# Last convolution pass finished in the upper partitions, one preparation loop for both images, border memsets and ten constant matmuls

## The chip, the cores and the metric

One Trainium2 chip; the kernel runs on one of its cores. A core has TensorE (matmuls; PE in the profile, PEld its weight loads), VectorE (DVE), ScalarE (ACT), GpSimd (POOL) and SyncE (SP, which only issues DMAs here). They run their own instruction streams and meet through semaphores. The metric is device time in microseconds, lower is better.

## The reference

Four blocks follow one another on an image pair x of shape (2, 64, 48, 48), all in float32:

```
x = gamma * local_attention(x, 7x7 window) + x
res = x; three times: res = gelu(conv3x3(softmax(q k) v) + bc);  x = x + res     # q, k, v = prelu(conv1x1(res))
x = x + channel_attention(layernorm(x));  x = x + w_out . gelu(depthwise3x3(w_in . layernorm(x)))
xh, z = split(x . W_in);  xh = silu(causal_conv2(xh));  dt_low, B, C = split(xh . W_x)
dt = softplus(dt_low . W_dt + b_dt);  h = exp(dt * A) * h + dt * B * xh;  y = (h . C + xh * D) * silu(z)
x = silu(group_norm(y . W_out)) + x                                              # tokens scanned in order
```

## The kernel before

An image has N = 2304 pixels, cut into six chunks of 384 (`NCH`, `CH`). The 128 partitions hold the 64 channels of image 0 below and of image 1 above (the tile `stream`, which is also the residual). Five functions stand one behind another, each with its own block of instruction streams and a barrier at its end; a barrier ends only when every engine has finished its stream. The order within a stream is that of the Python code: there is no scheduler. Work of different kinds is interleaved by step numbers (`JOBS`, `ended`).

`full_attention` makes six passes (three rounds, two images; `PASSES`). The 3x3 convolution of a pass is split in high and low halves: a chunk's nine matmuls leave two partial results, in partitions 0-63 and 64-127 of one PSUM bank. ScalarE copies the upper to `tmp` (line 974), VectorE adds it to the lower into `y[0:64]` (line 1105), ScalarE runs GELU over the whole image when all six chunks are there (`gelu`, line 995), and SyncE copies `y[0:64]` to `y[64:128]` by DMA (line 1146). The last pass belongs to image 1, so its residual add (line 1135) works on partitions 64-127 and waits for that copy. At the start GpSimd clears both padded attention tiles whole (line 1216).

`feed_forward` first runs the second `LayerNorm` (its matmuls with a matrix of ones give mean and variance; then ScalarE and VectorE finish without TensorE). GpSimd clears the padded hidden tile `hid` whole (line 1450) while VectorE builds six diagonal tap matrices `diag` (line 1570) ahead of its part of the norm. Then four tiles (two images, two halves of the 256 hidden channels) pass through: `expand` (64-row projection, line 1481), the 3x3 depthwise taps shared out between TensorE (`taps`, line 1491), ScalarE, VectorE and GpSimd (lines 1459 to 1467), GELU, and `contract` (line 1502) with a residual add on VectorE (line 1578). The contraction of image 0 runs inside tile 2, that of image 1 behind tile 3. It uses two PSUM banks in turn.

`mamba` prepares the scan (one block), scans (a second block) and ends with a group norm. The preparation projects `xh` for both images (line 1661), convolves it on VectorE, then takes image 0 and after it image 1: Silu (line 1697), six z projections, six B/C projections (line 1676, `wbc`), six dt projections of 4 rows (line 1684, `wdt`), and for softplus Exp (line 1713) and Ln (line 1715) on ScalarE and five passes over 128x2304 on VectorE (lines 1744 to 1754). ScalarE loads a table of functions whenever Silu, Exp and Ln follow one another. In the scan VectorE and GpSimd work side by side (lines 1883 and 1913).

"Constant matmuls" are already there ahead of attention: products of `ident` and a tile into a bank that nobody reads (line 760).

## Time and profile before

| | us |
|---|---|
| median of three timed runs (lowest to highest) | 1767.3 (1764.55 to 1768.41) |
| the profiled execution, its span | 1764.17, 1762.4 |
| TensorE busy, mean granted clock | 1521.5, 0.908 |
| VectorE, ScalarE, GpSimd busy | 1272.6, 1029.8, 1004.5 |

The stages lie one behind another: attention ends at 1151.7, channel attention at 1210.8, feed-forward at 1338.6, the preparation at 1429.5, the scan at about 1740. Times in the rows are from the span's start. A row of a timeline gives start, duration, engine, line, operation, and in brackets how long the engine idled before and which engine's result ended that. A granted clock of 1.00 is 2.4 GHz, 0.50 is 1.2 GHz. A float32 matmul shows as two records.

### The profile page before, as it was taken

Reading aid. Unit: us, or ns where it says so; the run is one execution under the profiler, and the core shown is the slowest. Engines: PE = TensorE matmul, PEld = TensorE weight load, DVE = VectorE, ACT = ScalarE, POOL = GpSimd, SP = SyncE. Lnnn points to the kernel's source line nnn. Section 1 sums busy time; section 2 is a strip of 40 time slices with the busy share of each in tenths; the row PEclk is TensorE's granted clock in tenths of the full one; section 3 lists DMA queues with packets and bytes.
Section 4 is the critical chain, followed back from the end, with each engine's and each line's share of the span. In section 5 each row is a group of like instructions: output and inputs, shape, how many; then the busy total and the mean of one; then the engine's idle time right before and its main releaser. Section 6 shows DMA issues by size and latency. Waiting matters only on the chain. (4 is left out here: it accounts for less than half of the span.)

```text
span 1762.4 us, 22180 instructions
## 1 busy us (share of the span) xinstructions
PE 1521.5 (86%) x7236; PEld 1186.4 (67%) x7236; DVE 1272.6 (72%) x1922; ACT 1029.8 (58%) x1590; POOL 1004.5 (57%) x770
## 2 busy tenths in 40 slices
PE   6999999989999998999899989866997747777776
PEld 4886788978888898889788988743443224444542
DVE  5886778768767776777677768345574579989985
ACT  2335667667776776666667767521643655545554
POOL 5114688569748865875687567401692025655552
PEclk9999999989998998999899989978896659989898
DMA  2100000000000000000000000000000000000000
GB/s 58 30 0 1 1 1 1 1 14 1 1 15 1 1 1 14 1 1 1 14 1 1 1 14 1 1 14 0 1 0 1 1 0 1 0 1 1 0 1 27
DMA packets 7878, 9.85 MB, mean 6 GB/s; under 512 B 6224, under 2 KB 6496, under 8 KB 7264
## 3 DMA queue, kind: packets, MB, share of 16 engines
q1 hardware_dynamic: 7504, 7.01, 2.0%
q10 hardware_dynamic: 272, 1.55, 0.3%
q8 instruction: 54, 0.88, 0.2%
q14 instruction: 48, 0.39, 0.1%
HBM read 2.33 MB, written 1.18 MB: 2 GB/s over the span
## 5 line engine op out<-in xcount | busy, mean ns | idle before, releaser
L1163 POOL TENSOR_TENSOR hsum<-hsum,hi 128x768 f32<-128x768 f32 x252 | 463.1, 1838 | 113.1 <-ACT hi L948 80.9
L1074 DVE TENSOR_TENSOR lo<-PS,hi 128x768 fp32r<-128x768 f32 x324 | 308.4, 952 | 125.9 <-ACT hi L948 124.1
L1059 DVE TENSOR_REDUCE kmx<-PS 128x1 f32<-128x512 f32 (+1 forms) x540 | 331.7, 631 | 35.6 <-PE PS L778 31.9
L938 ACT ACTIVATE PS<-PS 128x768 f32<-128x768 f32 x324 | 258.6, 798 | 74.1 <-PE PS L805 74.1
L948 ACT CAST hi<-PS 128x768 fp32r<-128x768 f32 x324 | 259.1, 800 | 10.0
L804 PE MATMUL PS<-q_hl,k_hh 128*128 128x384 f32 x648 | 237.6, 367 | 27.6 <-DVE lo L1074 26.3
L1913 POOL TENSOR_TENSOR hc<-h,cs 128x768 f32<-128x768 f32 x96 | 175.3, 1826 | 130.4 <-DVE h L1874 127.8
L821 PE MATMUL PS<-hi,vw 128*128 128x384 f32 x648 | 226.3, 349 | 0.0
L822 PE MATMUL PS<-lo,vw 128*128 128x384 f32 x648 | 226.0, 349 | 0.0
L805 PE MATMUL PS<-q_hm,k_l 65*128 65x384 f32 x648 | 225.8, 348 | 0.0
L778 PE MATMUL PS<-k_hh,q_hl 128*128 128x512 f32 (+1 forms) x540 | 217.9, 404 | 3.1 <-DVE full L1113 2.3
L1874 DVE TENSOR_TENSOR_SCAN h<-PS,last,dbx 128x768 f32<-128x768 f32 x96 | 174.3, 1816 | 8.0 <-ACT PS L1839 6.7
L1807 PE MATMUL PS<-hc,ident 128*128 128x384 f32 x384 | 152.3, 523 | 12.5 <-DVE yt L1879 10.8
L804 PEld LDWEIGHTS PS<-q_hl,k_hh 128*128 128x128 f32 x648 | 128.5, 198 | 49.2 <-DVE lo L1074 40.0
L1839 ACT ACTIVATE PS<-dt,amat 128x768 f32<-128x768 f32 x96 | 87.0, 906 | 91.7 <-DVE h L1874 91.7
L822 PEld LDWEIGHTS PS<-lo,vw 128*128 128x128 f32 x648 | 127.5, 197 | 9.0
L1789 PE MATMUL PS<-bc,hot_r 128*128 128x384 f32 x192 | 63.6, 416 | 79.1 <-DVE dbx L1863 59.5
L805 PEld LDWEIGHTS PS<-q_hm,k_l 65*128 65x128 f32 x648 | 128.5, 198 | 3.5
L821 PEld LDWEIGHTS PS<-hi,vw 128*128 128x128 f32 x648 | 128.3, 198 | 0.2 <-DVE lo L1074 0.2
L1163 POOL TENSOR_TENSOR hsum<-hi 128x768 f32<-128x768 f32 x36 | 65.4, 1816 | 100.0 <-ACT hi L948 80.0
L778 PEld LDWEIGHTS PS<-k_hh,q_hl 128*128 128x128 f32 x540 | 106.3, 197 | 23.4 <-DVE full L1113 10.8
L1807 PEld LDWEIGHTS PS<-hc,ident 128*128 128x128 f32 x384 | 77.4, 206 | 44.9 <-issue 19.1
(326 smaller groups left out, 2778.2 us busy)
## 6 DMA issues: line engine op xcount, KB each, us to landing
y<-y SPq DMA_DIRECT2D x6, 576.0 KB, 4.4
stream<-in_x ACTq DMA_DIRECT2D x1, 1152.0 KB
out<-res SPq DMA_DIRECT2D x3, 384.0 KB, 2.3
q<-qk_h SPq DMA_DIRECT2D x8, 45.6 KB
q<-qk_l SPq DMA_DIRECT2D x8, 45.6 KB
nat_conv<-in_L_conv_wc SPq DMA_DIRECT2D x2, 144.0 KB
k<-qk_h ACTq DMA_DIRECT2D x4, 45.6 KB
k<-qk_l ACTq DMA_DIRECT2D x4, 45.6 KB
```

What stands on the lines that cost most here:

```text
L778: pe.matmul(PS[:, bank(("key", g, j)), 0:at.stop - at.start], q_hl[b][:, q], k_hh[b][:, at], start=True, stop=True).then_inc(S["kmm"], 1)
L804: pe.matmul(o, k_hh[b][:, t], q_hl[b][:, chunk(c)], start=True, stop=False)
L805: mm = pe.matmul(o, k_l1[b][:, t], q_hm[:, g % 2, :], start=False, stop=True)
L821: pe.matmul(PS[:, BANK_O, 0:CH], vt[b][:, at:at + P], hi[:, n % NHI, h, :], start=first, stop=last)
L822: mm = pe.matmul(PS[:, BANK_O + 1, 0:CH], vt[b][:, at + C:at + C + P], lo[:, n % NLO, h, :], start=first, stop=last)
L938: act.activation(ps, ps, ACT.Exp).then_inc(S["pos"], 1)
L948: act.copy(hi[:, n % NHI, :, :], PS[:, BANK_S[n % 2]:BANK_S[n % 2] + 2, 0:CH]).then_inc(S["hi"], 1)
L1059: dve.tensor_reduce(kmx[:, g % 2, t, w:w + 1], PS[:, bank(("key", g, j)), 0:min(512, N - 512 * w)], AX.X, ALU.max).then_inc(S["kred"], 1)
L1074: dve.tensor_tensor(lo[:, n % NLO, :, :], PS[:, BANK_S[n % 2]:BANK_S[n % 2] + 2, 0:CH], hi[:, n % NHI, :, :].bitcast(F32), ALU.subtract).t ...
L1163: pool.tensor_tensor(hsum[:, g % 2], before, hi[:, n % NHI].bitcast(F32), ALU.add).then_inc(S["acc"], 1)
L1807: mm = pe.matmul(PS[:, BANK_Y + j, 0:CH], ident[:], hc[:, s % NB, j * CH:(j + 1) * CH], start=(s == 0), stop=(s == DS - 1))
L1913: pool.tensor_tensor(hc[:, s % NB, :], h[:, s % NB, :], cs[:, s % NB, :], ALU.mult).then_inc(s_hc, 1)
```

## The change

The convolution of the last pass puts its sum in partitions 64-127 (`halves`), where its residual add needs it; GELU and residual add go by chunks (first three chunks together), and the sixth DMA copy is gone. The clearing of the padded tiles is cut to their borders. Six constant matmuls stand behind layer norm 2, four behind the last contraction. The contraction of image 1 moves into tile 3 as far as the data allow. The preparation of the scan takes both images in one loop over 12 chunks, Exp of both and Ln of both behind it; one product `dtx` of image 0 goes from VectorE to GpSimd. In the last part of the diff the two loops over `len(TS) + 1` are TensorE's and ScalarE's, and the last hunk is VectorE's.

```diff
+HOLD_LN, HOLD_END = 6, 4
+SOON = 3
...
+        LAST = [("conv", PASSES - 1, c) for c in range(SOON, NCH)]
+        def halves(p):
+            low, high = slice(0, C), slice(C, P)
+            return (high, low) if p == PASSES - 1 else (low, high)
...
-                        act.copy(tmp[:, n % 2, :], PS[C:P, bank(j), 0:CH]).then_inc(S["ctmp"], 1)
+                        own, other = halves(p)
+                        act.copy(tmp[own, n % 2, :], PS[other, bank(j), 0:CH]).then_inc(S["ctmp"], 1)
...
+                def last_gelu(a, b):
+                    at = slice(a * CH, b * CH)
+                    act.wait_ge(S["ycp"], NCH * (PASSES - 1) + b)
+                    act.activation(y[C:P, at], y[C:P, at], ACT.Gelu, bias=T["bc"][C:P]).then_inc(S["lgelu"], 1)
...
                     if ended(i, 0) is not None:
                         sums(ended(i, 0))
+                    if ended(i, 0) == GROUPS - 1:
+                        last_gelu(0, SOON)
...
-                gelu(PASSES - 1)
+                for c in range(SOON, NCH):
+                    if c + 1 < NCH:
+                        side(("conv", PASSES - 1, c + 1))
+                    last_gelu(c, c + 1)
...
-                dve.wait_ge(S["ydup"], 16 * PASSES)
-                dve.tensor_tensor(stream[last, :], stream[last, :], y[last, :], ALU.add)
+                last_add(0, SOON, 1)
+                for c in range(SOON, NCH):
+                    if c + 1 < NCH:
+                        side(("conv", PASSES - 1, c + 1))
+                    last_add(c, c + 1, c + 2 - SOON)
...
-                for p in range(PASSES):
+                for p in range(PASSES - 1):
                     sp.wait_ge(S["gelu"], p + 1)
                     sp.dma_start(y[C:P, :], y[0:C, :]).then_inc(S["ydup"], 16)
...
-                    pool.memset(att[b][:].bitcast(F32), 0.0)
+                    for edge in (0, A1 - 1):
+                        pool.memset(att[b][:, edge, :].bitcast(F32), 0.0)
+                        pool.memset(att[b][:, 1:A1 - 1, edge:edge + 1].bitcast(F32), 0.0)
...
-                pool.memset(hid[:], 0.0).then_inc(S["zero"], 1)
+                for edge in (0, A1 - 1):
+                    pool.memset(hid[:, :, edge, :], 0.0).then_inc(S["zero"], 1)
+                    pool.memset(hid[:, :, 1:A1 - 1, edge:edge + 1], 0.0).then_inc(S["zero"], 1)
...
                 ln.pe(pe)
+                for _ in range(HOLD_LN):
+                    pe.matmul(PS[:, 7, :], ident[:], stream[:, 0:512], start=True, stop=True)
...
-                for c in range(NCH):
+                        if i == 3 and c >= 3:
+                            contract(1, c - 3)
+                for c in range(NCH - 3, NCH):
                     contract(1, c)
+                for _ in range(HOLD_END):
+                    pe.matmul(PS[:, 7, :], ident[:], act_h[:, 0, 0:512], start=True, stop=True)
...
-                for c in range(NCH):
+                        if i == 3 and c >= 4:
+                            add(1, c - 4)
+                for c in range(NCH - 4, NCH):
                     add(1, c)
...
+                    pool.wait_ge(S["dt"], 1)
+                    pool.tensor_tensor(dtx[:, 0, :], dt[:, 0, :], xc[:, 0, :], ALU.mult).then_inc(S["dtx"], 1)
...
+                    for n in range(len(TS) + 1):
+                        if n < len(TS):
+                            b, c = TS[n]
                             project(n, 1, "z_mm", "sz", 2)
-                        for n in image:
-                            at = chunk(TS[n][1])
                             pe.wait_ge(S["xc"], b + 1)
...
+                            pe.matmul(PS[:, 4 + n % 2, 0:CH], T["wbc"][:], xc[:, b, chunk(c)], start=True, stop=True
                                       ).then_inc(S["bc_mm"], 1)
...
+                        if n >= 1:
+                            m = n - 1
+                            b, c = TS[m]
+                            pe.wait_ge(S["dl"], m + 1)
...
+                            pe.matmul(PS[:, m % 2, 0:CH], T["wdt"][:], dl[:, b, chunk(c)], start=True, stop=True
                                       ).then_inc(S["dt_mm"], 1)
...
+                    for n in range(len(TS) + 1):
+                        if n % NCH == 0 and n < len(TS):
+                            b = n // NCH
+                            act.wait_ge(S["conv2"], b + 1)
+                            act.activation(xc[:, b, :], conv[:, b, :], ACT.Silu).then_inc(S["xc"], 1)
+                        if n < len(TS):
...
                             act.activation(sz[:, b, chunk(c)], PS[:, 2 + n % 2, 0:CH], ACT.Silu).then_inc(S["sz"], 1)
...
                             act.copy(dl[:, b, chunk(c)], PS[DL:DL + DTR, 4 + n % 2, 0:CH]).then_inc(S["dl"], 1)
...
+                        if n >= 1:
...
+                            act.activation(pre[:, b, chunk(c)], PS[:, m % 2, 0:CH], ACT.Identity, bias=T["bdt"][:]
                                            ).then_inc(S["pre"], 1)
+                            act.activation(mag[:, b, chunk(c)], PS[:, m % 2, 0:CH], ACT.Abs, bias=T["bdt"][:]
                                            ).then_inc(S["abs"], 1)
+                    for b in range(B):
                         act.wait_ge(S["abs"], (b + 1) * NCH)
                         act.activation(e[:, b, :], mag[:, b, :], ACT.Exp, scale=-1.0).then_inc(S["exp"], 1)
+                    for b in range(B):
                         act.wait_ge(S["exp"], b + 1)
                         act.activation(lg[:, b, :], e[:, b, :], ACT.Ln, bias=1.0).then_inc(S["ln"], 1)
...
+                        if b == B - 1:
+                            dve.wait_ge(S["dt"], b + 1)
+                            dve.tensor_tensor(dtx[:, b, :], dt[:, b, :], xc[:, b, :], ALU.mult).then_inc(S["dtx"], 1)
```

Three places where the order of the streams changes. First ScalarE at the end of attention, before (`tmp` receives the partial result of a convolution chunk, `osum` the attention sums, `attn` the transposed attention output):

```order
L974 COPY tmp<-PS 64x384 x2
L954 COPY osum<-PS 128x768
L963 CAST attn<-PS 64x8x48
L974 COPY tmp<-PS 64x384 x3
L995 ACT_TABLE_LOAD
L995 ACTIVATE y<-y,bc 64x2304
```

ScalarE in the same place, after:

```order
L983 COPY tmp<-PS 64x384 x2
L962 COPY osum<-PS 128x768
L1005 ACT_TABLE_LOAD
L1005 ACTIVATE y<-y,bc 64x1152
L971 CAST attn<-PS 64x8x48
L983 COPY tmp<-PS 64x384 x2
L1005 ACTIVATE y<-y,bc 64x384
L983 COPY tmp<-PS 64x384
L1005 ACTIVATE y<-y,bc 64x384 x2
```

The table load and the GELU of the first three chunks now stand ahead of the cast to `attn`; the other GELUs stand between and behind the last copies.

Second TensorE, from the last tile of feed-forward into the preparation, before (`hid,diag` are taps, `act_h,wout` contractions of two matmuls each, `stream,win` projections):

```order
L1502 MATMUL PS<-act_h,wout 64x384 x2
L1491 MATMUL PS<-hid,diag 128x384 x18
L1502 MATMUL PS<-act_h,wout 64x384 x12
L1447 UNCONDITIONAL_BRANCH
L1654 UNCONDITIONAL_BRANCH
L1661 MATMUL PS<-stream,win 128x384 x18
L1676 MATMUL PS<-xc,wbc 128x384 x6
L1684 MATMUL PS<-dl,wdt 128x384 x6
```

TensorE in the same place, after:

```order
L1526 MATMUL PS<-hid,diag 128x384 x3
L1537 MATMUL PS<-act_h,wout 64x384 x2
L1526 MATMUL PS<-hid,diag 128x384 x3
L1537 MATMUL PS<-act_h,wout 64x384 x8
L1558 MATMUL PS<-act_h,ident 128x512 x4
L1478 UNCONDITIONAL_BRANCH
L1697 UNCONDITIONAL_BRANCH
L1704 MATMUL PS<-stream,win 128x384 x13
L1717 MATMUL PS<-xc,wbc 128x384
L1704 MATMUL PS<-stream,win 128x384
L1717 MATMUL PS<-xc,wbc 128x384
L1727 MATMUL PS<-dl,wdt 128x384
```

Three contractions moved between the taps of the last three chunks, three stay behind them, four constant matmuls (`act_h,ident`) close the stage; in the preparation the three kinds of projection alternate by chunk.

Third VectorE at the end of the preparation, before (each image had these five passes, behind its own B/C chunks):

```order
L1744 TENSOR_SCALAR xh<-e 128x2304
L1747 TENSOR_TENSOR e<-e,xh 128x2304
L1748 SCALAR_TENSOR_TENSOR conv<-conv,dtx 128x2304
L1752 TENSOR_TENSOR dt<-conv,e 128x2304
L1754 TENSOR_TENSOR dtx<-dt,xc 128x2304
```

VectorE in the same place, after:

```order
L1792 TENSOR_SCALAR xh<-e 128x2304 x2
L1796 TENSOR_TENSOR e<-e,xh 128x2304
L1798 SCALAR_TENSOR_TENSOR conv<-conv,dtx 128x2304
L1802 TENSOR_TENSOR dt<-conv,e 128x2304
L1796 TENSOR_TENSOR e<-e,xh 128x2304
L1798 SCALAR_TENSOR_TENSOR conv<-conv,dtx 128x2304
L1802 TENSOR_TENSOR dt<-conv,e 128x2304
L1805 TENSOR_TENSOR dtx<-dt,xc 128x2304
```

Both images' passes now stand together behind all chunks, and the first image's `dtx` is no longer VectorE's.

## Rows read from the trace of the kernel before

**Rows 1.** Busy time and granted clock (PEclk) by stage: feed-forward, preparation of the scan.
```profile
core 0: us, PE busy (x) PEld busy (x) DVE busy (x) ACT busy (x) POOL busy (x), PEclk, DMA share, GB/s
1211.70:1339.40 127.70, 106.28 (x264) 47.24 (x264) 83.10 (x135) 56.32 (x111) 83.53 (x74) 0.88 0.00 0
1339.40:1429.80 90.40, 55.54 (x96) 23.14 (x96) 48.71 (x41) 51.02 (x75) 4.22 (x6) 0.59 0.00 0
```

**Rows 2.** Timeline of all engines, end of attention and start of layer norm 1.
```profile
start us, us, engine line op out<-in xcount [idle before <-releaser]
...
1141.16 0.55 DVE L1105 TENSOR_TENSOR y<-PS,tmp 64x384 f32<-64x384 f32 x1 [1.08 <-ACT tmp L974]
...
1142.44 2.21 ACT L995 ACTIVATE y<-y,bc 64x2304 f32<-64x2304 f32 x1
1144.68 0.46 SPq L1146 DMA_DIRECT2D y<-y  x1
1149.13 2.56 DVE L1135 TENSOR_TENSOR stream<-stream,y 64x2304 f32<-64x2304 f32 x1 [7.42 <-DMA y<-y]
...
1152.66 0.98 PE L1265 MATMUL PS<-stream,ones 128*128 128x384 f32 x1 [12.05 <-PEq L122]
```

**Rows 3.** Timeline, start of feed-forward: GpSimd's memset, VectorE's first subtraction.
```profile
1211.72 6.35 POOL L1450 MEMSET hid<- 128x7500 f32 x1 [84.02 <-POOLq L122]
...
1218.92 0.54 DVE L1278 TENSOR_TENSOR xcf<-stream,PS 128x384 f32<-128x384 f32 x1
```

**Rows 4.** Instructions that write the tile diag (duration min/median/max in ns, starts).
```profile
L1570 DVE TENSOR_SCALAR diag<-ident,wdw x6: 268/274/6382, 1211.8 to 1218.7; 128x128 f32<-128x128 f32 x6
```

**Rows 5.** Timelines of TensorE, ScalarE and VectorE, preparation of the scan.
```profile
1339.44 1.52 PE L1661 MATMUL PS<-stream,win 64*128 64x384 f32 x4 [1.47 <-PEq L122]
...
1341.33 13.20 PE L1661 MATMUL PS<-stream,win 64*128 64x384 f32 x24 [0.37 <-ACT xh L1693]
...
1342.45 0.48 ACT L1693 COPY xh<-PS 128x384 f32<-128x384 f32 x1 [0.80 <-PE PS L1661]
...
1355.42 2.13 ACT L1697 ACTIVATE xc<-conv 128x2304 f32<-128x2304 f32 x1
...
1411.65 0.57 ACT L1710 ACTIVATE xh<-PS,bdt 128x384 f32<-128x384 f32 x1
1412.24 1.28 ACT L1713 ACT_TABLE_LOAD   x1
...
1426.92 2.56 DVE L1754 TENSOR_TENSOR dtx<-dt,xc 128x2304 f32<-128x2304 f32 x1
```

**Rows 6.** Windows: TensorE idle after attention; in layer norm 1; in layer norm 2.
```profile
1140.60:1143.90 3.30, 0.01 (x1) 0.00 (x0) 0.55 (x1) 3.22 (x3) 0.00 (x0) 1.00 0.00 0
1152.60:1157.40 4.80, 4.74 (x8) 2.41 (x8) 1.69 (x4) 1.04 (x2) 0.00 (x0) 0.50 0.00 0
1219.40:1222.40 3.00, 2.89 (x5) 1.63 (x6) 1.08 (x3) 1.51 (x3) 0.00 (x0) 0.50 0.00 0
```

**Rows 7.** Timelines of TensorE: constant matmuls ahead of attention; first projection of feed-forward.
```profile
140.50 7.10 PE L760 MATMUL PS<-stream,ident 128*128 128x512 f32 x16 [0.97 <-PEq L122]
...
1234.39 2.90 PE L1481 MATMUL PS<-xnf,win 64*128 64x384 f32 x4 [5.79 <-ACT xnf L1305]
```

**Rows 8.** Windows with 64-row projections: feed-forward, then around the preparation's start.
```profile
1233.00:1244.40 11.40, 9.56 (x14) 4.19 (x14) 2.85 (x6) 7.01 (x14) 0.59 (x1) 0.50 0.00 1
1335.20:1341.90 6.70, 4.86 (x15) 2.06 (x14) 3.12 (x5) 2.25 (x4) 2.17 (x5) 1.00 0.01 2
1342.00:1354.00 12.00, 12.00 (x23) 5.89 (x21) 6.80 (x4) 4.70 (x10) 1.92 (x1) 0.50 0.00 1
```

**Rows 9.** Timeline of VectorE, end of feed-forward.
```profile
1328.87 0.57 DVE L1594 TENSOR_TENSOR PS<-PS,part 128x384 f32<-128x384 f32 x1 [1.10 <-POOL part L1467]
...
1338.00 0.56 DVE L1578 TENSOR_TENSOR stream<-stream,PS 64x384 f32<-64x384 f32 x1 [0.73 <-PE PS L1502]
```

**Rows 10.** Line 1883 (ns, min/median/max), and its first one beside GpSimd's multiply.
```profile
L1883 DVE TENSOR_TENSOR sz<-sz,yt x6: 957/1760/1770, 1494.7 to 1738.8; 128x768 f32<-128x768 f32 x6
...
1493.84 1.81 POOL L1913 TENSOR_TENSOR hc<-h,cs 128x768 f32<-128x768 f32 x1 [1.01 <-DVE h L1874]
...
1494.70 1.76 DVE L1883 TENSOR_TENSOR sz<-sz,yt 128x768 f32<-128x768 f32 x1
```

More of the change, by code:

```diff
@@ L668, in full_attention @@
         full = sb("full", [P, 2, CH])
-        tmp = sb("tmp1", [C, 2, CH])
+        tmp = sb("tmp1", [P, 2, CH])
         fold = sb("fold", [P, C + 1])
@@ L1104, in side @@
                                 dve.wait_ge(S["res"], 1)
-                        dve.tensor_tensor(y[0:C, chunk(c)], PS[0:C, bank(j), 0:CH], tmp[:, n % 2, :], ALU.add
+                        own, _ = halves(p)
+                        dve.tensor_tensor(y[own, chunk(c)], PS[own, bank(j), 0:CH], tmp[own, n % 2, :], ALU.add
                                           ).then_inc(S["ycp"], 1)
@@ L1122, in _ @@
                     for j in JOBS.get(i - 1, []):
-                        side(j)
+                        if j not in LAST[1:]:
+                            side(j)
                     if ended(i, 2) is not None:
@@ L1523, in _ @@
                 ln.act(act)
-                act.wait_ge(S["zero"], 1)
+                act.wait_ge(S["zero"], 4)
                 def copy(i, c):
@@ L1665, in _ @@
                         project(n, 0, "xh_mm", "xh", 0)
-                    for b in range(B):
-                        image = range(b * NCH, (b + 1) * NCH)
-                        for n in image:
+                    for n in range(len(TS) + 1):
+                        if n < len(TS):
+                            b, c = TS[n]
                             project(n, 1, "z_mm", "sz", 2)
-                        for n in image:
-                            at = chunk(TS[n][1])
                             pe.wait_ge(S["xc"], b + 1)
@@ L1693, in _ @@
                         act.copy(xh[:, b, 1 + c * CH:1 + (c + 1) * CH], PS[:, n % 2, 0:CH]).then_inc(S["xh"], 1)
-                    for b in range(B):
-                        image = [(b * NCH + c, c) for c in range(NCH)]
-                        act.wait_ge(S["conv2"], b + 1)
-                        act.activation(xc[:, b, :], conv[:, b, :], ACT.Silu).then_inc(S["xc"], 1)
-                        for n, c in image:
+                    for n in range(len(TS) + 1):
[4 more added lines that the diff above has]
+                        if n < len(TS):
+                            b, c = TS[n]
@@ L1699, in _ @@
                             act.wait_ge(S["z_mm"], n + 1)
                             act.activation(sz[:, b, chunk(c)], PS[:, 2 + n % 2, 0:CH], ACT.Silu).then_inc(S["sz"], 1)
-                        for n, c in image:
                             act.wait_ge(S["bc_mm"], n + 1)
                             act.copy(dl[:, b, chunk(c)], PS[DL:DL + DTR, 4 + n % 2, 0:CH]).then_inc(S["dl"], 1)
-                        act.wait_ge(S["xc"], b + 1)
-                        for n, c in image:
-                            act.wait_ge(S["dt_mm"], n + 1)
-                            act.activation(pre[:, b, chunk(c)], PS[:, n % 2, 0:CH], ACT.Identity, bias=T["bdt"][:]
+                        if n >= 1:
+                            m = n - 1
+                            b, c = TS[m]
+                            act.wait_ge(S["xc"], b + 1)
+                            act.wait_ge(S["dt_mm"], m + 1)
+                            act.activation(pre[:, b, chunk(c)], PS[:, m % 2, 0:CH], ACT.Identity, bias=T["bdt"][:]
@@ L1741, in _ @@
                                               ).then_inc(S["bc"], 1)
+                    for b in range(B):
                         dve.wait_ge(S["exp"], b + 1)
                         dve.tensor_scalar(mag[:, b, :], e[:, b, :], 1.0, 1.0, ALU.add, ALU.subtract).then_inc(S["d"], 1)
+                    for b in range(B):
                         dve.wait_ge(S["d"], b + 1)
```

22 lines of the change are left out of this document (10 added, 12 removed).

## The prediction, made before the change was run

> **What bounds the kernel now.** I read four views in this order. First the table of busy times by stage: in the feed-forward stage and in the scan's preparation no engine is saturated, and in the preparation the granted TensorE clock averages 0.59 [rows 1]. So both stages are chains of waits. Then the timeline at each place that the diff touches, to see which wait ends last there; the windows for the granted clock (1.00 is 2.4 GHz, 0.50 is 1.2 GHz); and the groups by line for the price of one instruction. Nothing in the chain of work that ended last is edited, and the scan ahead of it is only shifted.
>
> At the end of attention all engines wait for one relay: last add of the convolution, GELU over the whole image, a copy from partitions 0-63 to 64-127 by DMA, residual add; TensorE is idle 12.05 us [rows 2]. At the start of feed-forward VectorE writes six diagonal matrices that take 268 to 274 ns, but one took 6382 ns, and it ended with GpSimd's 6.35 us memset, at 1218.1 [rows 3, 4]. In the preparation ScalarE waits 0.80 for each 384-column projection and copies it in 0.48: TensorE delivers one in 1.28 us, at half clock [rows 5].
>
> **The change part by part.** The sum is against the profiled execution, 1764.17 us (span 1762.4).
>
> *1. Last convolution pass in the upper partitions.* The result is built where it is needed, so the DMA and its wait go, and GELU and add work by chunks. The first three chunks' GELU (table load included) comes behind the copy of the output sums, where ScalarE then waits for TensorE's transposes anyway; only the cast to the attention tile is queued behind it. What stays behind the last convolution add (1141.16 + 0.55 = 1141.71) is one 384-column GELU, about 0.5, and one add of 0.55: 1142.8. Before, the residual add ended at 1149.13 + 2.56 = 1151.69 [rows 2]. **-8.8** (-8.2 if the chunked adds queue worse on VectorE, -9 at best). SP loses one DMA with nothing queued behind it.
>
> The next stage then finds TensorE idle about 3 us instead of 12. The clock was still 1.00 in the 3.3 us after the last convolution matmul, and 0.50 for the first 4.8 us of the layer norm, whose eight records (four of its chunks) would take half as long at full clock [rows 6]. Bounds 0 and -2.4; I take the middle, **-1.2**.
>
> *2. Border memsets.* On `hid` 594 of 7500 columns are written, in four instructions: about 0.5 us by the old rate, 1 us with their starts. The six diagonal writes then need 6 x 0.27 = 1.6 us and the first layer-norm subtraction comes near 1214.0 instead of 1218.92 [rows 3, 4]: **-4.9** (-5.4 without any blocking, -4.2 if each small memset blocks one write). TensorE's pause shortens too; the clock was 0.50 just after the old pause [rows 6]. Bounds 0 and -1.9 (three chunks at 0.64 instead of 1.28), value **-1.0**. On the attention tiles two memsets shrink as well; the first user of those tiles is a cast behind a whole group of attention, which hides them: I cost it at 0, and at most their old length could matter if that cover were gone.
>
> Here the SBUF page of the Trainium skill (SBUF — State Buffer, Who interferes with whom) agrees with the row's length: a one-input VectorE operation that uses both ports and a GpSimd operation exclude each other for a whole instruction.
>
> *3. Six constant matmuls behind the second layer norm.* Eight such matmuls (16 records) took 7.1 us at full clock, so six take 5.1 to 5.3, inside an idle stretch of 5.79 [rows 7]: no delay, 0.5 us to spare. What they buy: the first projections at full clock. But the third waits for ScalarE, which first writes all normalised chunks, and 64-row projections alone are weak food for the clock: over 11.4 us of them it stayed 0.50 [rows 8]. At most four projections gain 0.64 each; bounds 0 and -2.6, value **-0.9**. GpSimd's 24 chunks follow one another from there (VectorE waits 1.10 for its last one [rows 9]), so this shift reaches the end of the stage.
>
> *4. Contraction of the second image inside the last tile, and four constant matmuls.* Before, four contractions lay behind the last depthwise add, 1328.87 + 0.57 = 1329.44; the last residual add came 0.73 + 0.56 = 1.29 after the one ahead of it, one contraction at full clock, and ended at 1338.56 [rows 9]. Now the third can start when the first one's residual add, put behind the 23rd chunk, frees its bank; three remain behind 1330, 3 x 1.28 = 3.84 us at full clock, and 3.4 us of constant matmuls. TensorE still pauses ahead of them, and the old four took about 8 us for 4 x 1.28 of work, some 5 of them at half clock; I let as much run so again: 1330 + 5.1 + (7.25 - 2.55) = 1339.8, and the stage's end waits for it. Against 1338.56: **+1.2** (-1.2 at full clock throughout, +2.5 if the clock rises one contraction later). Without the constants this edit would have gained over 2.
>
> *5. Clock over the twelve first projections of the scan's preparation.* Before, they began at full clock 1.47 us after the last contraction, waited 0.37 for ScalarE, lost the clock near 1341.9 and ran 12 us busy at 0.50 [rows 5, 8]. Now heavy matmuls stand 0.9 us ahead of them. If the clock holds, ten run at 0.64 instead of 1.28 from 1.9 us into the stage (1341.33 - 1339.44): the last copy lands at 1.9 + 6.4 + 0.5 = 8.8, and a table load of 1.28 later the Silu can start: 10.1 us in instead of 16.0 (1355.42). Bounds 0 and -5.8. No row shows such projections alone at full clock for long; the nearest, 2.5 us of them before the fall, speaks for the upper half. I judge it kept with 0.6 and take **-5.8**.
>
> *6. One loop for both images.* Per chunk TensorE now does z, B/C and dt projections in turn. Entered after an idle stretch it starts at half clock, with z on 64 rows and dt on 4 rows, whose activity has not raised it in any row here; so a round is 3 x 1.28 = 3.84. From the first Silu's end, 1355.42 + 2.13 = 1357.55 [rows 5]: 1.28 + 11 x 3.84 + 1.28, and 2.1 of waiting for the second image's Silu in the middle: 1404.5, last bias and Abs 1405.6. Before, that point was 1411.65 + 0.57 = 1412.22: three table loads and the gap between the images are gone. But then both images' tails come at once: load 1.28, two Exp of 2.12 (the Silu's 2.13), load 1.28, one Ln: 1414.5; then VectorE has 3 + 4 passes of 2.56 = 17.9: 1432.5, against 1426.92 + 2.56 = 1429.48 [rows 5]. **+3.0**. Before, the first image's passes lay beside ScalarE's next image.
>
> GpSimd takes over one product of 128x2304 (3 x 1.81 = 5.4 us by its 768-column multiply) beside VectorE's last four passes. In the scan a VectorE multiply with both inputs in SBUF takes 0.957 us, and 1.76 beside GpSimd: begun at 1494.70, it ended 0.81 after GpSimd's (1493.84 + 1.81 = 1495.65) [rows 10]. It waited for the whole instruction. So the 5.4 us add to the four passes, whoever goes first: **+5.4** (0 if they run together).
>
> The rule behind that row speaks against the edit: by the same page and section, VectorE with two SBUF inputs and GpSimd reading SBUF block each other fully. The trace agrees, 1760 against 957 ns. By the rule the product is exposed whole; without it this term is 0 and the sum 5.4 lower.
>
> Sum: -8.8 - 1.2 - 4.9 - 1.0 - 0.9 + 1.2 - 5.8 + 3.0 + 5.4 = -13.0, or 1751.2 on the profiled execution. The three timed runs lie 0.4 to 4.2 above that execution, their median 3.1; a timed run of the change should too: **1754**.
>
> **The rivals.**
> - *The first projections lose the clock as before* (term 5 is -0.4): 1754 + 5.4 = 1759.5. For it: 64 rows never raised the clock; against: they need only keep it. 0.25.
> - *The loop gets full clock.* B/C projections (128 rows) bring it up at the start, as they did for both images; the round falls from 3.84 to about 2.0. Up to the wait for the second Silu that saves 9 (1745); all the way 20 (1734). Against: two of three matmuls in a round use few rows. 0.18. The clock-gate page of the skill (TensorE: Matmul & The Clock Gate, Part 1) says that activity releases the throttle; by that alone a busy loop is at full clock and 1734 follows. The 12 busy us at 0.50 disagree [rows 8].
> - *No blocking between GpSimd and VectorE*: 1749. 0.06.
> - *Slower: the loop serialises.* If each round waits for ScalarE's four short writes (2.1 us) instead of running beside them, a round is 5.9 and the loop costs 11 x 2.1 = 23 more: 1777. From 1.2 us of waiting per round the gain is gone. Against: every bank pair lets TensorE run one chunk ahead. 0.05.
>
> **How the numbers follow.** Forecast 0.46, its own range 1750 to 1758 by the clock terms. With the rivals, 1743 to 1762 leaves out the loop at full clock throughout, the serial loop and sums of several bad ends. A measurement of this kernel can tell about 0.2%, 3.5 us, from no change. Only the serial loop, or lost clocks with every bound bad, brings it back above 1763.8: faster 0.92, same 0.03, slower 0.05.
>
> **What would show it.** Layer norm 1 starting some 9 us earlier; the first layer-norm subtraction of feed-forward about 2 us after the stage's start; TensorE ending that stage, with four constant matmuls last; granted clock 1.00 over the twelve projections; 3.8 us per round of the loop; VectorE's or GpSimd's pass stretched by the other at the end of the preparation. Wrong if a round is near 2 or near 6 us, or if the product overlaps without stretching anything.

## The result and the profile after

Timed side by side, the changed kernel took 1755.4 us (median of 17 runs, 1746.8 to 1765.0), the old one 1764.6 (17 runs, 1754.9 to 1775.3). The ratio is 0.9954, 95% interval 0.9934 to 0.9975: 8 us faster, between 4.4 and 11.6. The profiled execution of the changed kernel took 1750.23 us, span 1748.5, 13.9 less than the span before.

That the profiles differ by 13.9 and the timed runs by 8 has a reason ahead of the change. The last add of the last convolution ended at 1141.7 in the profile before and at 1133.9 in this one. 3.8 of these 7.8 us are there already when the stage of the six passes begins, behind code that the diff does not touch. Over the twelve profiled executions that share this attention code (this one and eleven experiments) that add ended between 1129.5 and 1150.3. So a span scatters by 20 us before the end of attention is reached, and I compare stages, each from its own start (the preparation from its first projection matmul):

| step of the prediction | before | after | difference | forecast |
|---|---|---|---|---|
| 1: last convolution add to end of attention | 9.98 | 1.23 | -8.8 | -8.8 |
| 1: channel attention | 60.0 | 59.2 | -0.9 | -1.2 |
| 2: start of feed-forward to the first subtraction | 7.2 | 1.6 | -5.6 | -4.9 |
| 2: from there to ScalarE's first copy | 18.2 | 16.9 | -1.3 | -1.0 |
| 3: first to sixth copy of the projections | 6.1 | 4.8 | -1.3 | -0.9 |
| tiles, to the last depthwise add | 86.2 | 85.5 | -0.7 | none |
| 4: from there to the preparation's first projection | 10.00 | 10.97 | +1.0 | +1.2 |
| 5: first projection to the first Silu | 16.0 | 11.2 | -4.8 | -5.8 |
| 6: first Silu to VectorE's last product | 74.1 | 91.2 | +17.2 | +8.4 |
| scan and the rest | 333.0 | 332.1 | -0.8 | none |

All rows together sum to -6.1, not to the forecast -13.0: step 6 cost 8.8 more than I had worked out, the other rows together 1.9 less. The rest of the 13.9 is the 7.8 of that one execution.

The end of attention, a timeline of the changed kernel (start and duration in us, engine, line, operation; in brackets the idle time before):

```profile
1133.21 1.33 ACT L1005 ACTIVATE y<-y,bc 64x384 f32<-64x384 f32 x2
1133.34 0.56 DVE L1126 TENSOR_TENSOR y<-PS,tmp 64x384 f32<-64x384 f32 x1 [0.57 <-ACT tmp L983]
1133.85 0.56 DVE L1140 TENSOR_TENSOR stream<-stream,y 64x384 f32<-64x384 f32 x1
1134.57 0.56 DVE L1140 TENSOR_TENSOR stream<-stream,y 64x384 f32<-64x384 f32 x1 [0.17 <-ACT y L1005]
...
1136.12 1.09 PE L1296 MATMUL PS<-stream,ones 128*128 128x384 f32 x2 [3.33 <-PEq L124]
```

The relay of [rows 2] is gone: behind the last convolution add (1133.34) stand one GELU of 384 columns and one residual add, and TensorE idles 3.33 us instead of 12.05.

The start of feed-forward in the same kernel, the place of [rows 3]:

```profile
1194.29 0.22 POOL L1482 MEMSET hid<- 128x150 f32 x1 [74.36 <-POOLq L124]
1194.33 1.59 DVE L1609 TENSOR_SCALAR diag<-ident,wdw 128x128 f32<-128x128 f32 x6 [0.91 <-PEq L124]
...
1195.85 0.54 DVE L1309 TENSOR_TENSOR xcf<-stream,PS 128x384 f32<-128x384 f32 x1
```

The six diagonal writes there (duration min/median/max in ns, as in [rows 4]):

```profile
L1609 DVE TENSOR_SCALAR diag<-ident,wdw x6: 270/404/687, 1194.3 to 1195.7; 128x128 f32<-128x128 f32 x6
```

The first of four short memsets takes 0.22 us (the last one ends at 1195.4); VectorE writes the six diagonal matrices in 1.59 us and subtracts at 1195.85. The short memsets still stretch some of the writes, to 687 ns at most instead of 6382.

The end of feed-forward, the place of [rows 9]:

```profile
1302.43 0.57 DVE L1633 TENSOR_TENSOR PS<-PS,part 128x384 f32<-128x384 f32 x1 [0.38 <-POOL part L1500]
1303.73 5.75 PE L1537 MATMUL PS<-act_h,wout 128*64 128x384 f32 x12 [2.03 <-DVE stream L1617]
...
1309.41 3.70 PE L1558 MATMUL PS<-act_h,ident 128*128 128x512 f32 x8
1309.52 0.56 DVE L1617 TENSOR_TENSOR stream<-stream,PS 64x384 f32<-64x384 f32 x1 [0.73 <-PE PS L1537]
1313.96 1.53 PE L1704 MATMUL PS<-stream,win 64*128 64x384 f32 x4 [0.85 <-PEq L124]
```

VectorE's last residual add ends at 1310.08, but the stage waits for TensorE's constants, which end at 1313.11. The last three contractions (six matmuls) took 5.75 us, since the clock was at half for the first of them. That is one of two outcomes of the same code. In eleven profiled executions that share this end of feed-forward, the first projection came 11.0 us behind the last depthwise add in five (this one among them) and 9.3 us in six, where the clock stayed at 1.00. `dtx_vector`, an experiment below, is one of the six:

```profile
1300.77 4.05 PE L1537 MATMUL PS<-act_h,wout 128*64 128x384 f32 x12 [2.02 <-DVE stream L1617]
```

The preparation in windows (busy time and count of each engine, then the granted clock; [rows 1] and [rows 8] answer to it): feed-forward, the first projections, the loop with its end, the passes behind it.

```profile
core 0: us, PE busy (x) PEld busy (x) DVE busy (x) ACT busy (x) POOL busy (x), PEclk, DMA share, GB/s
1194.30:1313.90 119.60, 110.00 (x284) 48.01 (x284) 77.54 (x135) 56.27 (x111) 78.28 (x76) 0.96 0.00 0
1313.90:1325.20 11.30, 9.01 (x26) 3.70 (x26) 9.67 (x6) 8.37 (x16) 4.18 (x5) 1.00 0.00 1
1325.20:1384.70 59.50, 54.55 (x70) 17.42 (x70) 16.02 (x26) 28.06 (x51) 0.00 (x0) 0.52 0.00 0
1384.70:1416.60 31.90, 0.00 (x0) 0.00 (x0) 25.21 (x9) 10.83 (x6) 7.27 (x1) 0.50 0.00 0
```

The first projections had full clock throughout. In the loop TensorE was busy for 54.55 of 59.5 us, at a clock of 0.52. One round of that loop, TensorE's timeline:

```profile
1333.20 1.65 PE L1704 MATMUL PS<-stream,win 64*128 64x384 f32 x2
1334.78 1.65 PE L1717 MATMUL PS<-xc,wbc 128*128 128x384 f32 x2
...
1337.93 1.65 PE L1704 MATMUL PS<-stream,win 64*128 64x384 f32 x2
```

A round takes 4.73 us (1333.20 to 1337.93), three matmuls started 1.58 apart. I had put 3 x 1.28 = 3.84. A row of the profile before, which I had not read, shows the 1.58 already: ScalarE at the change from the z projections to the B/C projections.

```profile
1363.49 0.49 ACT L1700 ACTIVATE sz<-PS 128x384 f32<-128x384 f32 x1 [0.79 <-PE PS L1661]
1365.07 0.47 ACT L1703 COPY dl<-PS 4x384 f32<-4x384 f32 x1 [1.09 <-PE PS L1676]
```

At half clock ScalarE waited 0.79 us for one z projection after the other ([rows 5] has the same wait at another place); for the first B/C projection it waited 1.09.

The end of the preparation, where GpSimd and VectorE meet:

```profile
1384.10 0.57 ACT L1755 ACTIVATE xh<-PS,bdt 128x384 f32<-128x384 f32 x1
...
1401.27 2.55 DVE L1796 TENSOR_TENSOR e<-e,xh 128x2304 f32<-128x2304 f32 x1
1401.44 7.27 POOL L1695 TENSOR_TENSOR dtx<-dt,xc 128x2304 f32<-128x2304 f32 x1 [83.00 <-DVE dt L1802]
1403.74 7.39 DVE L1798 SCALAR_TENSOR_TENSOR conv<-conv,dtx 128x2304 f32<-128x2304 f32 x1
1411.23 2.56 DVE L1802 TENSOR_TENSOR dt<-conv,e 128x2304 f32<-128x2304 f32 x1
```

GpSimd's product and VectorE's passes took turns. The product started at 1401.44 under a pass that ended at 1403.82; 4.89 us later it was done (1408.71), and the pass issued at 1403.74 ended 2.42 us behind that: 7.39 instead of 2.55.

### The profile page after: what moved, and what is told of

The parts are those of the page before. It is cut to its first block and busy times, and to the rows that moved or that the text cites. A ratio compares the mean times of both kernels' runs of the same rounds, so it can differ in the third digit from the quotient of the medians.

```text
span 1748.5 us, 22241 instructions
## 1 busy us (share of the span) xinstructions
PE 1524.1 (87%) x7256; PEld 1174.7 (67%) x7256; DVE 1269.2 (73%) x1924; ACT 1026.5 (59%) x1590; POOL 1002.7 (57%) x780
## 3 DMA queue, kind: packets, MB, share of 16 engines
HBM read 2.33 MB, written 1.18 MB: 2 GB/s over the span
## 5 line engine op out<-in xcount | busy, mean ns | idle before, releaser
L1840 PEld LDWEIGHTS PS<-bc,hot_r 128*128 128x128 f32 x192 | 33.0, 207 | 118.7 <-DVE dbx L1914 83.4
```

## The experiments

A stage "preparation" below goes from its first projection to the end of VectorE's last product: 90.0 us before, 102.4 after. The times are medians, the ratios those to the old kernel timed beside it.

**The product back on VectorE** (`dtx_vector`).

```diff
-                    pool.wait_ge(S["dt"], 1)
-                    pool.tensor_tensor(dtx[:, 0, :], dt[:, 0, :], xc[:, 0, :], ALU.mult).then_inc(S["dtx"], 1)
...
-                        if b == B - 1:
-                            dve.wait_ge(S["dt"], b + 1)
+                        dve.wait_ge(S["dt"], b + 1)
```

> The changed kernel with the first image's product dtx back on VectorE. Theory (VectorE and GpSimd exclude each other for whole instructions): the pass that took 7.39 us falls to 2.55 and a product of 2.56 is added, preparation 102.4 - 4.8 + 2.6 = 100.1. Rival (the pass was stretched by something else and the product was hidden): 102.4 + 2.6 = 105.0, with one pass still above 5 us.

Measured: preparation 100.6; 1751.7 us, ratio 0.9943 (0.9912 to 0.9974), not to be told apart from the change itself. The timeline of VectorE at the same place:

```profile
1397.18 2.56 DVE L1802 TENSOR_TENSOR dtx<-dt,xc 128x2304 f32<-128x2304 f32 x1
1399.66 2.55 DVE L1794 TENSOR_TENSOR e<-e,xh 128x2304 f32<-128x2304 f32 x1
1402.13 2.55 DVE L1796 SCALAR_TENSOR_TENSOR conv<-conv,dtx 128x2304 f32<-128x2304 f32 x1
```

The second image's pass into `conv`, which had taken 7.39 beside GpSimd's product, is back at 2.55. So the product and the pass exclude each other; moving the product to GpSimd did not hide it, it cost 1.8 us more than leaving it on VectorE (102.4 against 100.6).

**What a round of the loop costs** (`pairs`, `pad_loop`, `pad_z`). Two chunks at a time:

```diff
+                    for n in range(0, len(TS) + 2, 2):
+                        two = range(n, n + 2) if n < len(TS) else ()
+                        for m in two:
+                            project(m, 1, "z_mm", "sz", 2)
+                        for m in two:
...
+                        for m in range(max(n - 2, 0), n):
```

> The changed kernel with the loop over both images taken two chunks at a time (z, z, B/C, B/C, dt, dt): the same matmuls, half as many changes between the three sets of weights. Theory (each change of weights costs 0.30 us at half clock, since the first weight load behind it is not overlapped): 6 x 1.28 + 3 x 0.30 = 8.6 us for two chunks instead of 9.46, preparation 102.4 - 4.7 = 97.7. Rival (every matmul of the loop takes 1.58 because it waits for ScalarE or for a bank): unchanged, 102, or more.

Measured: preparation 82.8, not 97.7; 1735.3 us, ratio 0.9822 (0.9780 to 0.9863). TensorE's timeline (each row is a pair of matmuls), then two windows of the same kernel:

```profile
1343.52 1.55 PE L1704 MATMUL PS<-stream,win 64*128 64x384 f32 x4
...
1347.97 1.55 PE L1704 MATMUL PS<-stream,win 64*128 64x384 f32 x4
1351.55 2.93 PE L1719 MATMUL PS<-xc,wbc 128*128 128x384 f32 x4 [2.03 <-ACT xc L1743]
1354.41 2.92 PE L1728 MATMUL PS<-dl,wdt 4*128 4x384 f32 x4
...
1360.12 2.93 PE L1719 MATMUL PS<-xc,wbc 128*128 128x384 f32 x4
```

```profile
1339.00:1350.00 11.00, 10.52 (x28) 4.53 (x26) 5.02 (x10) 8.13 (x17) 0.00 (x0) 0.96 0.00 1
1351.50:1362.90 11.40, 11.35 (x16) 4.68 (x16) 3.27 (x6) 5.26 (x11) 0.00 (x0) 0.50 0.00 1
```

Where the clock was 0.50, two chunks took 8.57 us (1351.55 to 1360.12), as worked out. But the expectation missed the clock: after two B/C projections in a row it rose, and two chunks then took 4.45. It fell again behind the wait for the second Silu, and rose once more. Over the whole loop (1335.93 to 1372.51) it averaged 0.74, so most of what `pairs` gained is the clock: fewer changes were to give 4.7, and it gained 19.6.

All projections on 128 rows, by zeros in the weights:

```diff
-                        pe.matmul(PS[:, bank + n % 2, 0:CH], T["win3"][h, w * DI:(w + 1) * DI], stream[h, chunk(c)],
+                        pe.matmul(PS[:, bank + n % 2, 0:CH], T["win3_z"][:, b, w * DI:(w + 1) * DI], stream[:, chunk(c)],
...
-                            pe.matmul(PS[:, m % 2, 0:CH], T["wdt"][:], dl[:, b, chunk(c)], start=True, stop=True
+                            pe.matmul(PS[:, m % 2, 0:CH], T["wdt_z"][:], dl[:, b, chunk(c)], start=True, stop=True
```

> The changed kernel with every projection of the preparation run on 128 rows: the weights of the 64-row and of the 4-row projections are padded with zeros, the number of matmuls and of columns is the same (GpSimd builds the padded weights at the start of feed-forward and clears the padding of dl early in the preparation). Theory (a round of 4.73 us is three matmuls at half clock, and the few rows keep the clock there): granted clock 1.00 for most of the loop, rounds of 2.4 us, preparation 102.4 - 11 x 2.3 = 77. Rival 1 (the number of rows does not matter to the clock): 4.7 us rounds, 102. Rival 2 (ScalarE's four writes and the chain between the engines bound the round): the clock rises and the round stays above 3.8 us, 92 or more.

Measured: preparation 78.6, with the first Silu at 15.4 instead of 11.2; 1731.3 us, ratio 0.9807 (0.9769 to 0.9845). The clock was up 4 us into the loop and stayed at 1.00; rounds then took 1.93 us. TensorE's timeline, first at half and then at full clock:

```profile
1344.61 1.49 PE L1717 MATMUL PS<-stream,win_z 128*128 128x384 f32 x2
1345.89 1.49 PE L1731 MATMUL PS<-xc,wbc 128*128 128x384 f32 x2
1347.17 1.02 PE L1741 MATMUL PS<-dl,wdt_z 128*128 128x384 f32 x2
...
1350.61 0.81 PE L1731 MATMUL PS<-xc,wbc 128*128 128x384 f32 x2
1351.25 0.81 PE L1741 MATMUL PS<-dl,wdt_z 128*128 128x384 f32 x2
1351.90 0.81 PE L1717 MATMUL PS<-stream,win_z 128*128 128x384 f32 x2
```

Here the steps are 1.28 and 0.645 although the three sets of weights still alternate. So the 0.30 does not hang on the weights as such. With the z projections alone padded, the number of rows changes twice in a round (128, 128, 4) instead of three times:

> The changed kernel with the z projections alone run on 128 rows (weights padded with zeros); the B/C projections have 128 rows as before, the dt projections 4. It tells what the 0.30 us hang on that each matmul of the loop took beyond 1.28: a change of the weights happens three times in a round either way, a change of the number of rows now only twice. Theory (number of rows): the B/C projection starts 1.28 us after the z projection at half clock, or 0.65 at full clock, the other two steps stay 1.58 or 0.74 and more. Rival (any change of weights): 1.58 in all three, or the same step at full clock.

Measured: preparation 83.1; 1731.6 us, ratio 0.9814 (0.9774 to 0.9854). TensorE's timeline, one round at half and one at full clock:

```profile
1337.56 1.49 PE L1728 MATMUL PS<-xc,wbc 128*128 128x384 f32 x2
...
1340.56 1.65 PE L1715 MATMUL PS<-stream,win_z 128*128 128x384 f32 x2
1342.00 1.49 PE L1728 MATMUL PS<-xc,wbc 128*128 128x384 f32 x2
...
1345.00 0.81 PE L1728 MATMUL PS<-xc,wbc 128*128 128x384 f32 x2
...
1346.58 0.91 PE L1715 MATMUL PS<-stream,win_z 128*128 128x384 f32 x2
1347.33 0.81 PE L1728 MATMUL PS<-xc,wbc 128*128 128x384 f32 x2
```

A round takes 4.44 us at half clock (1337.56 to 1342.00) and 2.33 at full clock (1345.00 to 1347.33). That is 3.84 + 2 x 0.30, and 1.93 + 2 x 0.20: by the number of changes of rows, and not 4.73, by changes of weights. Where the extra time sits I had wrong: the start of B/C behind z came 1.44 us and 0.75 behind it, not 1.28 and 0.65; the 0.60 is spread over the three steps. The Trainium skill (TensorEngine Tiling (Array Packing), Key Properties) states that changing the tiling mode drains TensorE. The 0.30 us for one change at half clock and 0.20 at full clock fit that if fewer rows mean another mode; no run here shows the mode.

**The old order behind the new projections** (`old_prep`): the preparation's streams as they were, everything else as changed.

> The changed kernel with the preparation of the scan in its old order (image after image, product dtx of both on VectorE); everything else as changed. Preparation is counted from its first projection to the end of VectorE's last product: 102.4 us in the changed kernel's profile, 90.0 in the old one's. Theory (the one loop is what costs: rounds of 4.7 us at half clock and two serial tails): the old order behind the faster first projections (Silu 11.2 us into the stage instead of 16.0) takes 90.0 - 4.8 = 85.2, 17 less than the changed kernel, and the time is near 1755.4 - 17 = 1738. Rival (the order costs nothing by itself, the stage is slow because the clock falls after full-clock projections): 95 to 102, time 1748 or more.

Measured: preparation 84.9; 1738.1 us, ratio 0.9859 (0.9836 to 0.9882). With the old order the change is worth 24.8 us (0.0141 of the 1761.4 beside it); undoing the one loop gives 17.5 of the preparation back (102.4 against 84.9).

**The other steps** (`no_hold_ln`, `no_hold_end`, `old_end`, `old_head`). Without the six constants behind the layer norm (`HOLD_LN` 0):

> The changed kernel without the six constant matmuls behind the second layer norm. Theory (they give the first projections of feed-forward full clock): ScalarE's six first copies take 7.6 us from the first start to the last, as in the old kernel, instead of 6.3; 1.3 us longer. Rival (the clock over them does not hang on the constants): 6.3 us, no difference.

Measured: 6.1 from the first copy to the sixth (by starts), 4.8 to 5.1 in the other executions that have them, so 1.3 in place (the 7.6 and 6.3 of the expectation run to the seventh copy). The time, 1752.8 us, ratio 0.9951 (0.9914 to 0.9988), does not show it. In the profiled execution the clock was also lost over the first projections of the preparation (first Silu at 15.5), although the four constants ahead of them ran. From the last tile's taps to the third projection TensorE did the same work at the same times (to 0.05 us) as in `dtx_vector`, where the clock was kept; so these matmuls alone do not decide it, and the cause stays open.

Without the four constants at the end (`HOLD_END` 0):

> The changed kernel without the four constant matmuls at the end of feed-forward. Theory (they keep the clock up over the preparation's first projections, at the price of the stage's end): feed-forward ends with VectorE's last add, 3.0 us earlier (1310.1 instead of 1313.1 in the changed kernel's profile), and the twelve first projections lose the clock as in the old kernel, so the first Silu starts 16.0 us into the stage instead of 11.2: together 1.8 us longer. Rival (the last contractions alone keep the clock): Silu still at 11.2, 3.0 us shorter.

Measured: the stage's end 3.0 earlier, the first Silu at 15.5 instead of 11.2; 1757.1 us, ratio 0.9974 (0.9941 to 1.0008). By the profile the two stages together are 1.7 us longer than with the change, as the theory had it. The window of these projections, which had 1.00 in the change:

```profile
1318.10:1333.70 15.60, 13.26 (x26) 6.13 (x26) 9.68 (x6) 8.38 (x16) 4.18 (x5) 0.60 0.00 1
```

This is one execution, and `no_hold_ln` lost the clock with the constants in place. That the constants keep it is likely, not shown.

The contractions of the second image behind the last tile:

```diff
-                        if i == 3 and c >= 3:
-                            contract(1, c - 3)
-                for c in range(NCH - 3, NCH):
+                for c in range(NCH):
```

> The changed kernel with the second image's six contractions all behind the last tile, as in the old kernel, and the four constant matmuls still behind them. Theory (each contraction behind the tile is 1.3 to 2 us on the path to the stage's end): the preparation starts 9.97 + 3.4 = 13.4 us behind the last depthwise add instead of 10.9, so 2.4 us longer. Rival (the contractions wait for the same things wherever they stand): 10.9 again, no difference.

Measured: the preparation starts 12.3 behind the last depthwise add, 1.3 later than with the change, not 2.4; but the clock over the first projections was lost too, first Silu at 16.3. 1767.0 us, ratio 1.0012 (0.9989 to 1.0036). Its interval lies above that of the change (0.9934 to 0.9975), by some 10 us from ratio to ratio; the end of feed-forward and the preparation of the profiled execution show 6.9 of them.

Attention and the memset of `hid` as before (of the edit, the memset):

```diff
-                for edge in (0, A1 - 1):
-                    pool.memset(hid[:, :, edge, :], 0.0).then_inc(S["zero"], 1)
-                    pool.memset(hid[:, :, 1:A1 - 1, edge:edge + 1], 0.0).then_inc(S["zero"], 1)
+                pool.memset(hid[:], 0.0).then_inc(S["zero"], 1)
```

> The changed kernel with its first two parts undone: attention as in the old kernel (last pass in the lower partitions, one GELU, DMA, one residual add, whole clearing of the attention tiles) and the whole memset of hid. Theory: from the last convolution add to the end of attention 10.0 us instead of 1.2, channel attention 0.9 longer, ScalarE's first copy of feed-forward 25.4 us into the stage instead of 18.4: 16.6 us longer in all, near 1772. Rival (the DMA's wait or the blocked write were hidden beside something): less than 10 us of it comes back.

Measured: 9.98, 60.1 and 25.4, the old values at all three places, 16.7 in all; 1769.5 us, ratio 1.0032 (1.0003 to 1.0061).

**A faster version** (`per_image`, `per_image_hold`, `per_image2`). The loop runs once for each image on padded weights, Exp and Ln of the first image come ahead of the second loop, and the first image's passes lie beside it:

```diff
+                    for b in range(B):
+                        for i in range(NCH + 1):
+                            n = b * NCH + i
...
+                        act.wait_ge(S["abs"], (b + 1) * NCH)
+                        act.activation(e[:, b, :], mag[:, b, :], ACT.Exp, scale=-1.0).then_inc(S["exp"], 1)
+                        act.wait_ge(S["exp"], b + 1)
+                        act.activation(lg[:, b, :], e[:, b, :], ACT.Ln, bias=1.0).then_inc(S["ln"], 1)
```

> A version built on the findings: the changed kernel with the projections padded to 128 rows, the loop z, B/C, dt once for each image, Exp and Ln of the first image ahead of the second image's loop, its five VectorE passes spread beside the second image's chunks, both products dtx on VectorE. Theory (rounds of about 2.0 us on ScalarE once the clock is up, only the second image's passes at the end): Silu at 11.2, two loops of 13 and twice 6.8 for Exp and Ln with their table loads, 3.4 for the second Silu, 10.2 for the last four passes, and 2.5 for each image until the clock is up: preparation 72, against 102.4 and 90.0; time near 1755.4 - 30 = 1725. Rival (the chain between the engines bounds each round, or VectorE's passes hold up the second loop): 79 or more, no better than the padded single loop.

Measured: preparation 76.3, 4.3 over what was expected; 1733.2 us, ratio 0.9830 (0.9773 to 0.9888). In this version as in `pad_loop` the first Silu came some 15.5 us into the stage instead of 11.2, which accounts for those 4.3. The timeline of `pad_loop` shows why, VectorE's first write of 16 columns beside GpSimd's clearing of the padding:

```profile
1326.09 4.02 DVE L1781 TENSOR_SCALAR alog_c<-alog 128x16 f32<-128x16 f32 x1 [3.89 <-PEq L126]
1326.15 3.94 POOL L1697 MEMSET dl<- 96x4608 f32 x1
```

ScalarE's first instruction waits for that write. The constants of the next version fill both waits for a Silu:

```diff
+                                if i == 0:
+                                    if b:
+                                        pe.wait_ge(S["exp"], b)
+                                    for _ in range(HOLD_SCAN[b]):
+                                        pe.matmul(PS[:, 7, :], ident[:], stream[:, 0:512], start=True, stop=True)
```

> The same with four constant matmuls while TensorE waits for the first Silu and five while it waits for the second one. Theory (they cost nothing in the waits, and each loop starts at full clock): preparation 67 to 69, 4 us less than without them. Rival (the clock is up soon enough, or they delay the first B/C projection): the same 72, or up to 3 more.

Measured: preparation 73.7, 2.5 less than without the constants, the same late Silu in it; 1726.5 us, ratio 0.9813 (0.9766 to 0.9861). The last version takes two stalls away:

```diff
+                    pool.wait_ge(S["alog"], 1)
                     pool.memset(dl[0:DL], 0.0).then_inc(S["dlz"], 1)
...
                     for n in range(NCH, 2 * NCH):
                         split(n)
-                        if n < NCH + 2:
-                            (soft, step)[n - NCH](0)
+                    step(0)
                     times(0)
```

> The version with one loop for each image and constant matmuls in both waits, with two of its stalls taken away: GpSimd clears the padding of dl only after VectorE's first small write (which it had blocked for 3.9 us), and the first image's last two passes stand behind the second image's chunks instead of between them; the padded weights are built at the end of feed-forward. Theory: first Silu 11.2 us into the preparation instead of 15.4, second loop 2 us shorter: preparation 73.8 - 4.2 - 2.0 = 67.6, time near 1726 - 8 = 1718. Rival (the clock is lost over the first projections, or the passes are late at the end): 71 or more.

Measured: preparation 67.2; 1715.6 us, ratio 0.9738 (0.9707 to 0.9768). With GpSimd's memset behind it VectorE's first write took 0.17 us instead of 4.02, and the first Silu came at 11.2. Its windows: first projections, first loop, Exp and Ln with the second Silu, second loop, last passes.

```profile
1315.70:1328.00 12.30, 11.09 (x31) 4.74 (x30) 9.19 (x6) 7.90 (x15) 4.09 (x3) 1.00 0.00 1
1328.00:1344.00 16.00, 14.76 (x43) 7.57 (x41) 9.88 (x14) 14.34 (x27) 4.02 (x3) 1.00 0.01 2
1344.00:1357.00 13.00, 9.81 (x18) 4.61 (x19) 7.58 (x6) 11.71 (x10) 0.00 (x0) 0.74 0.00 0
1357.00:1371.00 14.00, 8.83 (x27) 4.67 (x25) 10.91 (x13) 13.52 (x24) 0.00 (x0) 0.97 0.00 0
1371.00:1385.00 14.00, 0.00 (x0) 0.00 (x0) 11.21 (x6) 3.31 (x4) 0.30 (x1) 0.50 0.00 0
```

The clock is 1.00, 1.00, 0.74 and 0.97 in the four stretches with matmuls. ScalarE is now busy for 51 of 69 us; VectorE's passes of the second image are the last 11.

## Why the prediction came out as it did

The direction and the range held: 1755.4 lies 1.4 above the predicted 1754 and inside 1743 to 1762. But the gain was 8, not 13 (6.1 by the stages), since one step failed. That the time still came so near 1754 is in part luck: the old kernel's median, 1767.3 of three runs when I added up, is 1764.6 of 17.

- **Step 1** (end of attention): as worked out, -8.8 for -8.8, and -0.9 for -1.2 behind it; undone, all of it came back.
- **Step 2** (border memsets): the mechanism was right, the size 0.7 short. I had set the six writes one behind the other, after the memsets; they start about 0.2 us apart, overlap, and began beside the memsets, which stretched the longest to 687 ns. Two small misreadings changed nothing: two writes, not one, had waited for the old memset (6382 and 6246 ns), and the four short ones clear 588 columns, not 594.
- **Step 3** (constants behind the layer norm): -1.3 for -0.9, and gone without the constants.
- **Step 4** (contractions and constants): +1.0 for +1.2; the stage's end waits for the constants, 3.0 us. That this execution met the value is in part luck: the clock fell there as I had assumed, but in six of the eleven executions with the same end it did not, and the step was -0.7 (9.3 against 10.0). What I had not priced is what the moved contractions may do for step 5: with all of them behind the tile, the clock over the next projections was lost in the one profile of `old_end`, and the timed runs were some 10 us slower.
- **Step 5** (clock over the first projections): kept, which I had given 0.6 and whose loss was the first rival. It was kept in this execution and in the five others that share TensorE's feed-forward and the 64-row projections, and lost in the three that changed either constants or contractions. Since one of the three had the same TensorE work just ahead as an execution that kept the clock, the reason I gave (heavy matmuls ahead) is not shown to be enough. -4.8 for -5.8: I had let a projection come every 0.64 us; ScalarE's copies came 0.74 apart on average, which I put down to the two banks they share, untested.
- **Step 6** (one loop): this is the step that failed, by the term "a round is 3 x 1.28 = 3.84". The clock stayed at half, as forecast; each of the three matmuls took 0.30 more because the number of rows changes from one to the next, and 11 rounds of 4.73 instead of 3.84 are 9.8 us. From the first Silu to the last Abs it was 59.5 instead of 50.2. The rest of the step was sized right: the stretched pass gave +4.8 for +5.4, and the stretch behind the last Abs took 31.7 for 32.3.
- **The rivals.** Not the serial loop: TensorE did not wait for ScalarE in a round. The loop at full clock did not come in the change, but it was close: taking two chunks at a time, or padding the z projections alone, brought it up for part of the loop (0.74 and 0.79 on average over it). That their times (1735 and 1732) are about what this rival had worked out (1734) proves nothing for it: it had the clock up all the way, and both runs also have fewer changes of rows. That the product and VectorE's passes would run side by side is refuted.

The scatter ahead of the change hid the failed step in the profiled pair: the span fell by 13.9, near the forecast 13.0, for the wrong reason.

What stays open: why the clock fell in some executions and not in others behind the same matmuls, at the end of feed-forward and over the first projections (in `no_hold_ln` the four constants ran as in the change).

## What to carry to other kernels

When a loop interleaves matmuls of different numbers of rows, price each change of rows from a row where one such matmul follows another, not from a run of equal ones; zeros in the weights can be cheaper than the change. Before two loops are merged, ask what the second one hid: here it covered the first image's passes, and the stretch behind the last Abs grew from 17.3 to 31.7 us (the prediction had priced that; with the product on VectorE it is 29.5). And compare stages, each from its own start, when spans scatter by more than the effect.

## What the runs showed of the hardware

- A change in the number of rows from one matmul to the next cost 0.30 us at half clock (rounds of 4.73, 4.44 and 3.84 us with three, two and no changes) and 0.20 at full clock (2.33 and 1.93 us with two and none).
- The same matmuls ran at a clock of 0.52 over 59.5 us in one order and at 0.74 over the loop of 36.6 us in another, two chunks at a time; with zeros padded to 128 rows the clock rose 4 us into the loop and stayed at 1.00 to its end.
- The same code met two clocks: six contraction matmuls behind the same tile took 5.75 us in one execution and 4.05 in another.
- A GpSimd memset of 3.94 us kept VectorE's write of 16 columns for 4.02 us. The Trainium skill (SBUF — State Buffer, Who interferes with whom) says that whoever issues first has the shared ports for the whole instruction and the other is fully blocked; here VectorE's row starts 0.06 us ahead of the memset's and still ended with it, which I read as: the start in a row need not be the moment at which the ports are taken. No run tests that reading.
